# VectorE's and GpSimd's order taken from one list scheduler, polynomial in single operations, the norm's next step 8 slots behind

### What does this kernel compute?

```python
h = _layernorm(x, axis=-1) * (1 + ca) + sa
# in _L0_attn_ref(h, ...): 32 heads of q and k (width 8), 16 of v (width 16)
scores = jnp.einsum('bhtd,bhsd->bhts', q, k)
attn_w = jax.nn.softmax(scores.astype(jnp.float32), axis=-1)
aw = aw[:, :, 0] - lam * aw[:, :, 1]
attn = jnp.einsum('bhts,bhsd->bhtd', aw, v)
normed = x32 * rsqrt(mean(x32 * x32, axis=-1, keepdims=True) + 1e-05)
x = x + ga * (normed * subln_w * (1.0 - LAMBDA_INIT) @ Wo.T)
h = _layernorm(x, axis=-1) * (1 + cb) + sb
x = x + gb * _L0_ffn_ref(h, L0_ffn_weight)   # ternary weight
```

### What was edited?

A list scheduler in the kernel's tables (`order_of`) walks the slots with estimated costs in ns and returns one list per batch. VectorE executes that list, GpSimd derives its own order from the same list. The polynomial's blocks become seven single entries (`share_part`), statistics and application of a norm become two entries, and the norms of a segment get an earliest time and a due slot. In the table of TensorE's pieces, step 2 of an "e" job (the transposes of the normed rows) may open 8 slots after the step before it closed, where it was 3. The arithmetic of each operation and the number of banks that VectorE takes stay.

```diff
+    NORMED = 8
+    THREE, TWO, OVER, EARLY = 1335, 910, 500, 6
...
-    WORK_AT = {}
-    for k in range(ALL_SEGS):
-        reads = [slot_of(n) for places in d_places(k) for n in [bank_id(k, u, j) for u, j in places]]
-        at = []
-        if SHARED[k] == 1:
-            at = [reads[1], reads[1] + 2, reads[1] + 4]
-        elif SHARED[k] == 2:
-            at = [reads[1], reads[2], reads[3], reads[3] + 2, reads[3] + 4, reads[3] + 6]
-        for i, s in enumerate(at):
-            WORK_AT.setdefault(s, []).append((k, i // 3, i % 3))
...
-                if opens and s < closed + APART and not last:
...
+    SHARE_COST = (695, 1230, 695, 1225, 1225, 1225, 1225)
+    STARTS = [0]
+    for s in range(ALL_SLOTS):
+        STARTS.append(STARTS[-1] + (TWO if any(n in D_ORDER for n in slot_banks(s)) else THREE))
+
+    def evacuation(s, kind, i):
+        return 815 if kind == "a" and i < 2 or kind == "e" and i in (2, 3) else 850 if kind == "m" else 700
+
+    def first_slot(kind, job, i, start):
+        return next((s for s in range(start, ALL_SLOTS) if any(step == (kind, job, i, 0) for step in STEPS_AT[s])), ALL_SLOTS)
+
+    def order_of(b):
+
+        order, later, clock, before = [], [], 0, b * BATCH_UNITS - 1
+
+        def put(entry, cost):
+            nonlocal clock
+            order.append(entry)
+            clock += cost
+            if entry[0] == "sums" and (entry[1] % 2 or entry[1] == ALL_SEGS - 2):
+                later.append((slot_of((entry[1] + 1) * SEG_BANKS) + 12, clock + 3300, 900, ("norms", entry[1])))
+            elif entry[0] == "read" and D_ORDER[entry[1]] % 2:
+                share = D_ORDER[entry[1]] // 2
+                due = GROUP_SLOT.get(next(g for g in range(entry[1] // SEG_BANKS * NB, ALL_SEGS * NB) if entry[1] in group_banks(g)), ALL_SLOTS)
+                later.extend((due, 0, SHARE_COST[part], ("share", share, part)) for part in range(7))
+            elif entry[0] == "evacuate" and entry[1] == "a" and 2 <= entry[3] < 6:
+                later.append((ALL_SLOTS, 0, 1400 if entry[3] < 4 else 2040, ("bounds", entry[2], entry[3] - 2)))
+            elif entry[0] == "evacuate" and entry[1] == "e" and entry[3] == 1:
+                due = first_slot("e", entry[2], 2, entry[4])
+                later.append((due - EARLY, 0, 2300, ("e_stats", entry[2])))
+            elif entry[0] == "e_stats":
+                due = first_slot("e", entry[1], 2, 0)
+                later.append((due - 2, clock + 1300, 1400, ("e_apply", entry[1])))
+            elif entry[0] == "a_stats":
+                later.append((first_slot("a", entry[1], 0, 0), clock + 1300, 1400, ("a_apply", entry[1])))
+
+        def fill(until, slot):
+
+            while later:
+                later.sort(key=lambda task: task[0])
+                shares = [task for task in later if task[3][0] == "share"]
+                heads = [task for task in later if task not in shares or task is shares[0]]
+                ready = [task for task in heads if task[0] <= slot] or [task for task in heads if task[1] <= clock and clock + task[2] <= until + OVER]
+                if not ready:
+                    return
+                later.remove(ready[0])
+                put(ready[0][3], ready[0][2])
+
+        if b:
+            later.append((b * BATCH_SLOTS + 12, STARTS[b * BATCH_SLOTS] + 9000, 900, ("norms", b * GP * SEGS - 1)))
+        clock = STARTS[b * BATCH_SLOTS]
+
+        def flush_shares():
+
+            for task in sorted((task for task in later if task[3][0] == "share"), key=lambda task: task[3]):
+                later.remove(task)
+                put(task[3], task[2])
+
+        for s in range(b * BATCH_SLOTS, (b + 1) * BATCH_SLOTS):
+            unit, start = unit_of(s), STARTS[s]
+            body, u, seg, v = unit // BODY, unit % BODY, unit // NB, unit % NB
+            first, before = unit > before, unit
+            if first:
+                if u == M_TURN[0] - 18 and body % GP == GP - 1 and b < B - 1:
+                    fill(start, ALL_SLOTS)
+                    put(("means", b + 1), 3500)
+                if u == (8 if body == LATE - 2 else 2 * NB + 12) and (body % GP == 0 and b > 0 or body == LATE):
+                    later.append((s + 10, 0, 1250, ("gates", b - 1 if body % GP == 0 else b)))
+                if u == norm_at(body) and body + 1 < (B - 1) * GP:
+                    later.append((s + 12, 0, 2300, ("a_stats", body + 1 + NC)))
+                if halved(body, u) and v == 11:
+                    fill(start, ALL_SLOTS)
+                    put(("last_sums", 0), 3000)
+                if halved(body, u) and v == 13:
+                    put(("last_norms", 0), 1500)
+            for n in slot_banks(s):
+                if n in D_ORDER:
+                    fill(start - 300, s - 1)
+                    if D_ORDER[n] - 2 * SHARES[n // SEG_BANKS] < 2:
+                        flush_shares()
+                    clock = max(clock, start - 300)
+                    put(("read", n), 700)
+            at = start + 400 + (1000 if GROUPS_AT[s] else 0)
+            for g in GROUPS_AT[s]:
+                if g % NB == NB - 1 and g // NB % (GP * SEGS) < GP * SEGS - 1:
+                    fill(at, s)
+                    clock = max(clock, at)
+                    put(("sums", g // NB), 3370 if g // NB % 2 else 2270)
+            for p, step in enumerate(STEPS_AT[s]):
+                if step[3] == PIECES - 1:
+                    fill(at + 430 * (p + 1), s)
+                    clock = max(clock, at + 430 * (p + 1))
+                    put(("evacuate", *step[0:3], s), evacuation(s, step[0], step[2]))
+            fill(STARTS[s + 1], s)
+            clock = max(clock, start)
+        fill(0, ALL_SLOTS)
+        if b < B - 1:
+            order.append(("sums", (b + 1) * GP * SEGS - 1))
+        return order
...
+            for b in range(B):
+                if b == B - 1:
+
+                    pool.wait_ge(m_evacuated, B * M_STEPS)
+                    for tile in keys[2:]:
+                        nc.gpsimd.memset(tile.bitcast(F32), SQUARE_PAIR).then_inc(late_cleared, 1)
+                held, shares = [], SHARES[b * GP * SEGS]
+                for what, *task in order_of(b):
+                    if what == "a_stats":
+                        a_power(task[0])
+                    elif what == "e_stats":
+                        e_power(task[0])
+                    elif what == "sums" and (task[0] % 2 and task[0] < ALL_SEGS - 1 or task[0] == ALL_SEGS - 2):
+                        rows = slice(0, P if task[0] % 2 else 64)
+                        pool.wait_ge(seg_ms_done, task[0] // 2 + 1)
                         nc.gpsimd.tensor_tensor(seg_rs[rows, :], seg_ms[rows, :], neg_half[rows, :], ALU.pow).then_inc(seg_rs_done, 1)
+                    elif what == "evacuate" and task[0] == "a" and 2 <= task[2] < 6:
+                        held.append(task)
+                    elif what == "share" and task[1] == 6:
+                        shares = task[0] + 1
+                    if shares == SHARES[min(ALL_SEGS, unit_of(held[0][3]) // NB + 1)] if held else False:
+                        if shares:
+                            pool.wait_ge(d_done, shares)
+                        for kind, job, i, slot in held:
+                            a_split_parts(job, i - 2)
+                        held = []
+                for kind, job, i, slot in held:
+                    a_split_parts(job, i - 2)
...
+            def share_part(share, part):
+
+                k = D_BANKS[2 * share] // SEG_BANKS
+                j = share - SHARES[k]
+                link, y, out = Chain(dve, d_chain, share * D_LINKS + part), block_y(j), d_blocks[j]
+                if part == 0:
+                    dve.wait_ge(d_read, 2 * (share + 1))
+                    link.then(V.tensor_scalar(d_n, y, ROUND, -ROUND, ALU.add, ALU.add))
+                elif part == 1:
+                    link.then(V.scalar_tensor_tensor(d_y[:, :], d_n, SHIFT, y, ALU.subtract, ALU.subtract))
+                elif part == 2:
+                    link.then(V.tensor_scalar(d_n.bitcast(mybir.dt.int32), d_n, BIAS, 2.0 ** 25, ALU.add, ALU.mult))
+                elif part == 3:
+                    link.then(V.scalar_tensor_tensor(out, d_y[:, :], -POLY[0], d_y[:, :], ALU.add, ALU.mult))
+                elif part == 4:
+                    link.then(V.scalar_tensor_tensor(out, out, POLY[1], out, ALU.add, ALU.mult))
+                elif part == 5:
+                    link.then(V.scalar_tensor_tensor(out, out, POLY[2], d_y[:, :], ALU.add, ALU.mult))
+                else:
+                    V.scalar_tensor_tensor(out, out, -POLY[3], d_n, ALU.add, ALU.mult).then_inc(d_done, 1)
+                    dve.wait_ge(d_done, share + 1)
...
-                    for k, j, part in WORK_AT.get(s, ()):
-                        (share_round, share_middle, share_end)[part](k, j)
```

(74 more changed lines are left out.)

### Where does the old version spend its time?

One profiled execution on the slowest core, in us unless ns is written; L12 is line 12 of the kernel. 1 busy time (PEld: TensorE's weight loads), 2 busy tenths in 40 slices (PEclk: granted clock), 3 DMA queues, 4 the chain that ended last, 5 costly groups with the idle time before them and its releaser, 6 DMA issues.

```text
span 3665.6 us, 76854 instructions
## 1 busy us (share of the span) xinstructions
PE 3433.7 (94%) x32302; PEld 801.0 (22%) x32302; DVE 2586.7 (71%) x3808; ACT 3540.2 (97%) x2808; POOL 335.9 (9%) x229
## 2 busy tenths in 40 slices
PE   8999999999899999999999999999999999989998
PEld 5212111122122222222222222222221222211222
DVE  6687878764567686776367768677547787778876
ACT  5999999999999999999999999999999999999997
POOL 3010001010010100101001010100100000000001
PEclk9999999999999999999999999999999999999999
DMA  6111110111110111110111101111103011000000
GB/s 193 27 32 39 31 30 21 34 37 33 38 40 22 43 40 39 49 36 20 36 47 49 36 20 36 42 45 36 42 18 74 24 35 36 11 22 16 20 22 26
DMA packets 103702, 136.90 MB, mean 37 GB/s; under 512 B 9917, under 2 KB 88717, under 8 KB 103341
## 3 DMA queue, kind: packets, MB, share of 16 engines
q1 hardware_dynamic: 102524, 131.01, 12.6%
q10 hardware_dynamic: 816, 0.79, 0.1%
HBM read 72.50 MB, written 59.19 MB: 36 GB/s over the span
## 4 chain that ended last, share of the span: by engine, by line
ACT 57%; issue 17%; PE 15%; DVE 9%; POOL 1%; DMA 0%; SPq 0%; ACTq 0%; DVEq 0%; POOLq 0%
ACT probs L1052 57%; PE ps L1197 8%; PE ps L1169 4%; PE ps L1084 2%; POOL seg_rs L978 1%; PE ps L1092 1%; DVE d_y L1547 1%; DVE wmod_sb L1558 1%; DVE wmod_sb L1557 1%; DVE wmod_sb L1553 1%; DVE wmod_sb L1552 1%; DVE wmod_sb L1540 0%; DVE seg_t L1622 0%; DVE stats L1395 0%; DVE gates L1548 0%
## 5 line engine op out<-in xcount | busy, mean ns | idle before, releaser
L1052 ACT ACTIVATE probs<-ps 128x1536 f32<-128x1536 f32 (+1 forms) x2732 | 3503.1, 1644 | 70.0 <-PE ps L1169 69.3
L1197 PE MATMUL ps<-probs,values 128*32 128x512 f32 x14600 | 2062.7, 610 | 13.3 <-DVE seg_t L1622 11.9
L1169 PE MATMUL ps<-queries,keys 25*128 25x512 f16 x7680 | 1009.1, 387 | 172.9 <-ACT probs L1052 132.3
L1169 PEld LDWEIGHTS ps<-queries,keys 25*128 25x128 f16 x7680 | 250.8, 91 | 1973.9 <-ACT probs L1052 1823.8
L1197 PEld LDWEIGHTS ps<-probs,values 128*32 128x32 f32 x14600 | 300.8, 108 | 430.2 <-issue 408.7
L1622 DVE STREAM_TRANSPOSE seg_t<-ps 128x512 f32<-128x512 f32 x127 | 91.0, 717 | 369.4 <-PE ps L1197 369.4
L1540 DVE TENSOR_SCALAR d_y<-ps 128x512 f32<-128x512 f32 x240 | 164.1, 684 | 215.1 <-PE ps L1169 204.4
L978 POOL TENSOR_TENSOR seg_rs<-seg_ms,neg_half 128x16 f32<-128x16 f32 x64 | 185.7, 2901 | 1302.9 <-DVE seg_ms L1635 1302.9
L1553 DVE SCALAR_TENSOR_TENSOR wmod_sb<-wmod_sb 128x1024 f32<-128x1024 f32 x204 | 249.9, 1225 | 7.0
L1558 DVE SCALAR_TENSOR_TENSOR wmod_sb<-wmod_sb,gates 128x1024 f32<-128x1024 f32 x204 | 249.9, 1225 | 7.0
L1552 DVE SCALAR_TENSOR_TENSOR wmod_sb<-d_y 128x1024 f32<-128x1024 f32 x204 | 249.1, 1221 | 3.8
(11 more groups left out here) (181 smaller groups left out, 1745.6 us busy)
## 6 DMA issues: line engine op xcount, KB each, us to landing
v_scr<-a_v SPq DMA_DIRECT2D x16, 1024.0 KB, 5.6
values<-v_scr SPq DMA_DIRECT2D x29, 512.0 KB
queries<-q_scr SPq DMA_DIRECT2D x116, 96.0 KB
keys<-k_scr SPq DMA_DIRECT2D x116, 96.0 KB
e_x<-in_x_dram SPq DMA_DIRECT2D x18, 512.0 KB, 5.8
attn_scr<-seg_o SPq DMA_DIRECT2D x254, 32.0 KB
e_attn<-attn_scr SPq DMA_DIRECT2D x31, 256.0 KB, 3.6
out_dram<-e_y SPq DMA_DIRECT2D x15, 512.0 KB, 3.2
```

Of the source, the lines that this page charges most:

```text
L1052: nc.scalar.activation(probs[:, s % PRING, at, :], ps[:, base + at.start:base + at.stop:at.step, :], ACT.Exp, scale=1.0 / SQUARE).then_inc ...
L1169: last = nc.tensor.matmul(ps[:, score_bank(n), :], keys[buf][at, u * P:(u + 1) * P], queries[buf][at, tc * CH:(tc + 1) * CH], start=True, ...
L1197: last = nc.tensor.matmul(pv[row:row + VW, :], values[buf][:, n % SEG_BANKS // HEADS, j // 2, :], probs_of(n), start=(i == 0), stop=(i == ...
```

### What were the times without the change?

| quantity | before |
|---|---|
| time, median of 3 | 3668.73 us (3667.99 to 3670.83) |
| profiled execution: time, span | 3667.38 us, 3665.6 us |
| ScalarE (ACT) busy | 3540.2 us (97%) |
| TensorE matmul (PE) busy | 3433.7 us (94%) |
| VectorE (DVE) busy | 2586.7 us (71%) |
| GpSimd (POOL) busy | 335.9 us (9%) |
| granted TensorE clock, mean | 0.989 of full |

### Faster or slower?

The edit saved 1.6% of the run time.

The kernel after takes 3609.11 us (median of 4, 3607.35 to 3610.80) against 3669.78 us for the kernel before: a ratio of 0.9835, 95% interval 0.9818 to 0.9852, about 61 us less. The profiled execution took 3607.35 us with a span of 3605.5 us. ScalarE is busy 3534.4 us (98%), VectorE 2588.9 us (72%, 2586.7 before), and the mean granted TensorE clock is 0.998 (0.989 before). VectorE does the same work; only its order differs.

What follows compares the result with a forecast made beforehand. The prediction took ScalarE's exponentials to bound the kernel. Saving half to two thirds of TensorE's 58.7 us of waits, less new collisions, meant about 31 us off 3668.7, so 3638 us, range 3612 to 3670 us.

Steps and rivals of the forecast that it cites:

- ScalarE bounds the kernel and only its idle time can go: ScalarE's 2732 exponentials, busy 3503.1 us, stay as they are; only 70.0 us idle can go, 69.3 of it waiting for scores.
- a block of polynomial work or a norm's statistics stands ahead of an urgent read or transpose: In VectorE's order, this work delays TensorE in few, long stalls up to 5.5 us; TensorE's waits together 58.7 us.
- half to two thirds of TensorE's 58.7 us of waits for VectorE would be saved: At TensorE's reads, transpose and applied norm, the new order saves this share, less new collisions: about 31 us.
- the whole 69.3 us, 3599 us, was out of reach: Not all of ScalarE's wait for scores can go, as the kernel's start and end have waits of their own.
- the 8 slots remove most of the 7.8 us of the applied norm: At TensorE's wait for the applied norm, the 8 slots should remove most of 7.8 us.
- the sums, one block, would bring new collisions with reads: In VectorE's new order, the sums, one block priced at 3370 ns, cost a little of the saving through new collisions.
- The way to the other side: VectorE waits where slots drift from estimates; 39 read stalls each 0.5 us longer add some 20 us: 3688 us; slower: 0.14.

### Why was the prediction right in direction and too small in size?

The kernel became faster because TensorE, and through it ScalarE, no longer stands for late VectorE work: ScalarE's wait for scores fell from 69.3 to 13.9 us while the time fell by 61 us. The largest single cause was the norm's application, which stood with a 1.12 us wait for GpSimd ahead of the transpose that frees the value product's bank. Moving only that application behind the segment's sums in the old order, on top of the 8 slots between a norm and its transposes, took 28 us off (3671.49 to 3643.75 us).

- That ScalarE bounds the kernel and only its idle time can go: right. Its exponentials stayed at 2732, and 55.4 of the 60.1 us of the profiled spans are its waiting.
- That TensorE is late because a block of polynomial work or a norm's statistics stands ahead of an urgent read or transpose in VectorE's order: right in kind, and only in part in the work named. Ahead of the eight late transposes stood the statistics, the wait for GpSimd's power and the application, and moving the application alone brought the 28 us. The longest wait, 5.5 us, was VectorE standing for the DMA of the gates with a read behind it; moving the gates later took another 11 us, where the trace shows a stall of 7.4 us. A block of the polynomial stood ahead of the longest wait for an applied norm (4.2 us) and, with the bounds, ahead of some of the smaller late reads.
- That half to two thirds of TensorE's 58.7 us of waits for VectorE would be saved, 31 us in all: this step missed, and it was mis-sized twice. TensorE's waits are not what ScalarE loses: at the eight late transposes TensorE waited 15.1 us and ScalarE 25.2 us (the sum of its idle pieces there), as TensorE caught up at a granted clock of 0.50 behind the pause. "TensorE: Matmul & The Clock Gate" in the Trainium skill, Part 1, says that "the default state is throttled, and activity releases the throttle"; the trace agrees, with 0.50 and then 0.66 in the two stretches of 2 us behind a wait of 2.40 us, and 1.00 after them. And the share that went was nearly four fifths, of TensorE's waits (45.5 of 58.7 us) as of ScalarE's (55.4 of 69.3 us), not half to two thirds: the long stalls had few causes, and the long stalls at norms and gates are gone from the trace after. Of the 13.9 us that stay, 9.5 us stand at the starts of the three later batches (1.62, 3.83 and 4.03 us); in the trace before 5.9 us stood there. In both kernels VectorE pauses 3.2 to 3.3 us ahead of its first read of such a batch, for nothing that the profile shows (9.7 us in three pieces after, 9.9 us before).
- That the whole 69.3 us, 3599 us, was out of reach because start and end have waits of their own: the time did stay 10 us above that, but mostly for another reason. The 69.3 us are waits of the exponentials alone; most of the start's and the end's waiting stands in other rows (ScalarE's reads of transposed rows wait 10.7 and 11.0 us in the trace before, and 11.0 us each after), and what stayed lies mostly at the starts of batches. The time came in 3 us under the low end of the range, 3612 us.
- That the 8 slots remove most of the 7.8 us of the applied norm: wrong by themselves. With them alone the kernel took 3671.49 us, no difference (ratio 1.0001, 0.9992 to 1.0011): the wait was gone, but those for the transpose and for the polynomial's end grew by 4.9 us together. With the new list they are worth about 9 us: with 3 slots there it took 3617.80 us, though the two intervals just overlap.
- That the sums, one block, would bring new collisions with reads: not seen. Five pieces of 0.30 us of ScalarE's idle time in the trace after stand at a read right behind the sums, and five such pieces stand in the trace before.
- The way to the other side, drift between estimated costs and real slots: not seen. TensorE's wait for reads fell from 35.8 to 12.1 us. What the list does depend on is the size of its entries: with the polynomial in three blocks instead of seven single operations the same list took 3773.85 us, and the value product stood 106.1 us for the polynomial's end. The prediction named neither this dependence nor its size.

What stays open: hand moves in the old order (8 slots, application, gates, and a segment's norms four units later) reached 3628.65 us, a ratio of 0.9884. The remaining 18 us to the kernel after (0.9835) weren't divided between single operations, the other places in the list and GpSimd's order. Part of them is a stall that the last move made: the norms' results are reloaded later there, and TensorE stands 5.8 us for the load behind them.

### What carries over to other kernels?

When a bound engine has little idle time, take its own idle row as what can be won, lay its stalls out one by one, and look at what the in-order helper engine did just before each: a two-part task with another engine's result in its middle should be split, with the urgent release between its parts. Price a stall with the slower TensorE clock behind it. A list scheduler that fits work into gaps can be worse than a hand order when its entries are large, as with the polynomial in three blocks here (3773.85 against 3669.78 us); check the size of its entries before trusting its order. When a result is moved later, look at who loads it next.

### What did the runs show of the hardware?

Behind a wait of TensorE of 2.40 us the granted clock fell to 0.50 in the next stretch of 2 us, and ScalarE lost 3.36 us; over the whole kernel the mean granted clock rose from 0.989 to 0.998 when the pauses went. A VectorE wait of 91.1 us for GpSimd, in pieces up to 3.1 us, fell to 8.2 us when a segment's norms were moved later. The time fell by only 4 us, as the same move made TensorE stand 5.8 us in two pieces for a DMA load that now came late.
